# Edge masks of dense graph attention: seeded into PSUM by ScalarE instead of added by TensorE and VectorE

**Profiler page.** One profiled execution on the slowest core, in us unless ns is written; L12 is line 12 of the kernel. 1 busy time (PEld: TensorE's weight loads), 2 busy tenths in 40 slices (PEclk: granted clock), 3 DMA queues, 4 the chain that ended last, 5 costly groups with the idle time before them and its releaser, 6 DMA issues.

```text
span 842.1 us, 22919 instructions
## 1 busy us (share of the span) xinstructions
PE 759.0 (90%) x8798; PEld 654.6 (78%) x8798; DVE 742.9 (88%) x914; ACT 494.8 (59%) x1013; POOL 255.0 (30%) x206
## 2 busy tenths in 40 slices
PE   0278999999999999999998688899999999999996
PEld 0166777777777777777775467899999999999996
DVE  6785999999999999999994548999999999999971
ACT  4879667677676776776774251535545544545534
POOL 4772000000000000000000320655665765765756
PEclk9999999999999999999999799999999999999999
DMA  9821223123132132131131612223343342342400
GB/s 261 264 78 80 81 92 144 78 107 126 78 126 107 78 138 95 78 156 78 78 156 79 249 66 79 79 81 100 146 162 94 149 162 93 150 162 92 152 7 11
DMA packets 17661, 96.63 MB, mean 115 GB/s; under 512 B 2610, under 2 KB 8860, under 8 KB 11100
## 3 DMA queue, kind: packets, MB, share of 16 engines
q1 hardware_dynamic: 14572, 90.02, 28.1%
q0 software_dynamic: 3056, 6.17, 2.9%
HBM read 51.55 MB, written 44.63 MB: 114 GB/s over the span
## 4 chain that ended last, share of the span: by engine, by line
PE 72%; DVE 12%; issue 10%; ACT 5%; DMA 1%; DVEq 1%; POOL 0%; POOLq 0%; ACTq 0%; PEldq 0%; PEld 0%
PE bank L1303 18%; PE bank L1292 16%; PE bank L1131 14%; PE bank L1121 6%; PE bank L1160 5%; DVE oh_key L908 5%; PE bank L1158 5%; DVE kT L845 3%; PE bank L1289 3%; PE bank L1255 2%; ACT kT L550 1%; PE bank L1260 1%; PE bank L1098 1%; DVE junk L755 1%; ACT qT L539 1%
## 5 line engine op out<-in xcount | busy, mean ns | idle before, releaser
L489 POOL TENSOR_TENSOR sm<-sm,mbc 128x768 f32<-128x768 f32 x100 | 174.3, 1776 | 98.0 <-ACT mbc L710 98.0
L1131 PE MATMUL bank<-wsb,hvb 128*128 128x512 f32 (+1 forms) x350 | 165.2, 577 | 13.7 <-DVE kT L845 12.5
L1158 PE MATMUL bank<-oh_key,oh_lo 128*128 128x100 bf16 x1600 | 170.5, 208 | 1.9 <-ACT wst L614 1.9
L1160 PE MATMUL bank<-oh_key,oh_lo 128*128 128x50 bf16 x3200 | 170.8, 187 | 0.0
L1160 PEld LDWEIGHTS bank<-oh_key,oh_lo 128*128 128x128 bf16 x3200 | 163.8, 97 | 1.1
L1292 PE MATMUL bank<-qT,kT 128*128 (+1 forms) x1250 | 161.4, 278 | 1.2 <-DVEq L180 1.2
L1158 PEld LDWEIGHTS bank<-oh_key,oh_lo 128*128 128x128 bf16 x1600 | 155.8, 97 | 7.7 <-issue 5.5
L1292 PEld LDWEIGHTS bank<-qT,kT 128*128 128x128 f32 x1250 | 157.6, 195 | 3.9 <-DVEq L180 1.3
L1303 PE MATMUL bank<-vals,sm 128*128 128x129 f32 x1250 | 155.0, 281 | 0.0
L1303 PEld LDWEIGHTS bank<-vals,sm 128*128 128x128 f32 x1250 | 151.0, 196 | 0.1
L596 ACT COPY wsb<-bank 128x512 f32<-128x512 f32 (+1 forms) x175 | 88.0, 553 | 106.5 <-PE bank L1121 106.5
(11 more groups left out here) (125 smaller groups left out, 740.8 us busy)
## 6 DMA issues: line engine op xcount, KB each, us to landing
gt<-gst SPq DMA_DIRECT2D x25, 1600.0 KB, 5.6
gl_sb<-gt SPq DMA_DIRECT2D x25, 1600.0 KB, 6.7
records<-rec SPq DMA_DIRECT2D x1, 2015.0 KB, 8.2
out<-res SPq DMA_DIRECT2D x24, 64.0 KB, 1.5
src_i<-in_src SPq DMA_DIRECT2D x1, 403.0 KB, 5.8
w_in<-in_edge_weight SPq DMA_DIRECT2D x1, 403.0 KB, 6.3
dst_i<-in_dst SPq DMA_DIRECT2D x1, 403.0 KB, 6.8
dstn_i<-in_dst_next SPq DMA_DIRECT2D x1, 403.0 KB, 7.1
```

The source lines that it names most:

```text
L489: pool.tensor_tensor(part, part, top, ALU.subtract).then_inc(sub_done, 1)
L1131: T.matmul(ps(6 + at)[:, 0:n], hvb[:, w, :], wsb[:, at, 0:n], start=True, stop=True).then_inc(l0_mm, 1)
L1158: T.matmul(cells, lo, oh_key[:, u, m, 0:2 * KEYS, i], start=True, stop=False, skip_group_check=True)
L1160: ins = T.matmul(cells[:, KEYS:2 * KEYS], lo, oh_key[:, u, m, (1 + w) * KEYS:(2 + w) * KEYS, i], start=False, stop=w == 2, skip_group_chec ...
```

**Starting point.**

| what | value |
|---|---|
| time, median of 3 runs | 850.38 us (849.42 to 850.85) |
| the profiled execution: its time, its span | 843.88 us, 842.1 us |
| busy share of the span: TensorE, VectorE, ScalarE, GpSimd | 90%, 88%, 59%, 30% |
| 560 to 800 us (19 tiles of the attention): TensorE, VectorE, ScalarE, GpSimd busy | 239.92, 228.44, 116.01, 149.83 us |
| granted TensorE clock in that stretch | 1.00 |
| mask addition L991, groups of 6 blocks, of 8 | 952 ns, 1226 ns |
| maximum L1042 | 3620 ns |
| mask row by ScalarE, L683 | 1575 ns |
| exponential L714 of 8 blocks | 1042 ns |

**Reference program.**

```python
q = h @ Wq + bq;  k = h @ Wk + bk;  v = h @ Wv + bv
logits = jnp.sum(q[dst] * k[src], axis=-1) / d ** 0.5
m = segment_max(logits, dst)
ex = jnp.exp(logits - m[dst])
alpha = ex / segment_sum(ex, dst)[dst]
agg = segment_sum(alpha[:, None] * v[src], dst)
out = x + elu(agg + h @ Ws + bs)
```

**Patch.** ScalarE writes the mask of every group, the ReLU of -STEEP times gl, into the group's PSUM banks (`seed`) after VectorE has read the group before out of them. TensorE accumulates the scores on that (start=False); the queries are projected with a negative scale, so PSUM holds mask minus score, and VectorE's `mask` subtracts PSUM from gl. The mask products, the bf16 mask, the negative identity and the lifts go. 16 small products ahead of the stage write all four banks once (`primed`). ScalarE's and VectorE's orders within a step change, and the product with ones moves ahead of group 3's scores.

```diff
-            def mark_absent(t, v, turn):
-
+            def seed(t, v, turn, g):
+
+                a, n = SG[g][0], min(SG[g][1], NT - SG[g][0])
                 act.wait_ge(gl[v], turn * 16 + 16)
-                if not isinstance(t, int) or t >= 2:
-                    act.wait_ge(s_ready, (t - 1) * NSG)
-                nc.scalar.activation(absent[:, v % 2, LIFTED:], gl_sb[:, v, LIFTED:NT * P], ACT.Relu, scale=-STEEP).then_inc(absent_ready, 1)
+                act.wait_ge(masked, t * NSG + g + 1)
+                nc.scalar.activation(score_bank(g)[:, 0:n * P], gl_sb[:, v, a * P:(a + n) * P], ACT.Relu,
+                                     scale=-STEEP).then_inc(seeded, 1)
...
             def act_step(t, v, turn):
-                if not live(t - 1) and live(t + 2):
-                    mark_absent(t + 2, (v + 2) % RING, turn + (v + 2) // RING)
+                def next_seed(g):
+                    if live(t + 1):
+                        seed(t + 1, (v + 1) % RING, turn + (v + 1) // RING, g)
+
+                if live(t):
+                    seed(t, v, turn, 2)
+                    seed(t, v, turn, 3)
                 if live(t - 1):
...
                     nc.scalar.copy(mbc[:, w % 2, :], ps(7)[:, 0:P]).then_inc(mbc_ready, 1)
-                    for g, (a, n) in enumerate(SG):
+                for g, (a, n) in enumerate(SG):
+                    if g == NSG - 1 and live(t - 3):
+                        elu(t - 3, (v - 3) % 2)
+                    if live(t - 1):
                         act.wait_ge(sub_done, 2 * NSG + s * NSG + g + 1)
                         part = sm[:, w, a * P:(a + n) * P]
                         nc.scalar.activation(part, part, ACT.Exp).then_inc(exp_done, 1)
-                        if g == NSG - 2 and live(t + 2):
-                            mark_absent(t + 2, (v + 2) % RING, turn + (v + 2) // RING)
...
+                    if g < 2:
+                        next_seed(g)
+
+            act.wait_ge(primed, 1)
+            seed(0, 0, 0, 0)
+            seed(0, 0, 0, 1)
...
             def mask(t, v, g):
                 a, n = SG[g]
                 dve.wait_ge(s_ready, t * NSG + g + 1)
-                if g < LIFT:
-                    dve.wait_ge(lifted, t * LIFT + g + 1)
                 V.tensor_tensor(twos(v, a, n).rearrange("p k d i -> p k i d"),
+                                gl_sb[:, v, a * P:(a + n) * P].rearrange("p (k i d) -> p k i d", d=P, i=2),
                                 score_bank(g)[:, 0:n * P].rearrange("p (k i d) -> p k i d", d=P, i=2),
-                                gl_sb[:, v, a * P:(a + n) * P].rearrange("p (k i d) -> p k i d", d=P, i=2),
-                                ALU.add).then_inc(masked, 1)
-
-            def lift(t, v, turn, g):
-
-                part = gl_sb[:, v, SG[g][0] * P:(SG[g][0] + SG[g][1]) * P]
-                if g == 0:
-                    dve.wait_ge(gl[v], turn * 16 + 16)
-                V.scalar_tensor_tensor(out=part, in0=part, scalar=STEEP, in1=part, op0=ALU.mult, op1=ALU.min).then_inc(lifted, 1)
+                                ALU.subtract).then_inc(masked, 1)
...
                     mask(t, v, 0)
-                if live(t + 1):
-                    lift(t + 1, (v + 1) % RING, turn + (v + 1) // RING, 0)
+                if now:
+                    mask(t, v, 1)
                 if before:
...
-                if now:
-                    mask(t, v, 1)
...
-                if live(t + 1):
-                    for g in range(1, LIFT):
-                        lift(t + 1, (v + 1) % RING, turn + (v + 1) // RING, g)
...
+            pe.wait_ge(proj_a, 2 * NC)
+            for i in range(4):
+                for j in range(4):
+                    ins = T.matmul(ps(i)[:, j * P:(j + 1) * P], ident_b[:], ident_b[:], start=j == 0, stop=j == 3,
+                                   skip_group_check=True)
+            ins.then_inc(primed, 1)
             end_stage(pe, 3)
 
             def scores(t, v, g):
                 a, n = SG[g]
-                if g == LIFT:
-                    pe.wait_ge(absent_ready, t + 1)
-                pe.wait_ge(masked, t * NSG + g + 1)
-                for b, e in ((0, 4), (4, min(n, NT - a))):
-                    if g >= LIFT:
-                        T.matmul(score_bank(g)[:, b * P:e * P], minus_b[:], absent[:, v % 2, (a + b) * P:(a + e) * P],
-                                 start=True, stop=False, skip_group_check=True)
-                    for j in range(b, e):
-                        ins = T.matmul(score_bank(g)[:, j * P:(j + 1) * P], kT[:, (a + j) * P:(a + j + 1) * P],
-                                       qT[:, bass.ds(t * P, P)], start=g < LIFT, stop=True, skip_group_check=True)
+                pe.wait_ge(seeded, t * NSG + g + 1)
+                for j in range(min(n, NT - a)):
+                    ins = T.matmul(score_bank(g)[:, j * P:(j + 1) * P], kT[:, (a + j) * P:(a + j + 1) * P],
+                                   qT[:, bass.ds(t * P, P)], start=False, stop=True, skip_group_check=True)
                 ins.then_inc(s_ready, 1)
...
                 if now:
                     scores(t, v, 2)
-                    scores(t, v, 3)
                 if before:
                     pe.wait_ge(dg_ready, t)
                     pe.wait_ge(mbc_ready, t)
                     T.matmul(ps(7)[:, 0:P], ones[:], diag[:], start=True, stop=True).then_inc(mb_ready, 1)
+                if now:
+                    scores(t, v, 3)
```

More of the change, by code:

```diff
@@ L78 @@
 NSG = len(SG)
-LIFT = 2
-LIFTED = SG[LIFT][0] * P
 RING = 4
@@ L133, in build_gnn @@
         tiny_col = sb(outer, "tiny_col", [P, 1])
-        minus_b = sb(outer, "minus_b", [P, P], BF16)
         WS_, WN_, WQ_, WK_, WV_, WX_ = range(6)
@@ L293, in build_gnn @@
         s34.close()
-        absent = hv[:].bitcast(BF16).rearrange("p t f -> p (t f)").rearrange("p (k c) -> p k c", k=2)
         gl = [sem(f"gl{k}") for k in range(RING)]
-        absent_ready, lifted, pad_ready = sem("absent_ready"), sem("lifted"), sem("pad_ready")
+        seeded, primed, pad_ready = sem("seeded"), sem("primed"), sem("pad_ready")
         s_ready, masked, mx_ready, mt_ready, m_ready, dg_ready, mb_ready, mbc_ready = (
@@ L695, in _, with elu @@
                 nc.scalar.activation(qT[:, cols], pair(2)[:, 0:CW], ACT.Identity, bias=bcol[:, 3:4],
-                                     scale=float(D) ** -0.5).then_inc(proj_a, 1)
+                                     scale=-float(D) ** -0.5).then_inc(proj_a, 1)
                 if d + 2 < NC:
                     root(d + 2)
-                if d in (1, 3):
-                    mark_absent(d // 2, d // 2, 0)
             end_stage(act, 3)
-            def act_step(t, v, turn):
-                if not live(t - 1) and live(t + 2):
-                    mark_absent(t + 2, (v + 2) % RING, turn + (v + 2) // RING)
+            def elu(d, u):
+                part = neg[:, u, :]
+                act.wait_ge(pre_ready, 2 + d + 1)
+                act.wait_ge(out_ready, d + 1)
+                nc.scalar.activation(part, pre[:, u, :], ACT.Relu, scale=-1.0).then_inc(elu_exp, 1)
+                nc.scalar.activation(pos[:, u, :], pre[:, u, :], ACT.Relu).then_inc(pos_ready, 1)
+                act.wait_ge(elu_exp, 3 * d + 1)
+                nc.scalar.activation(part, part, ACT.Exp, scale=-1.0).then_inc(elu_exp, 1)
+                act.wait_ge(elu_exp, 3 * d + 2)
+                nc.scalar.activation(part, part, ACT.Identity, bias=-1.0).then_inc(elu_exp, 1)
+            def act_step(t, v, turn):
+                def next_seed(g):
[4 more added lines that the diff above has]
+                    seed(t, v, turn, 3)
                 if live(t - 1):
@@ L801, in _ @@
             V.tensor_copy(ident_b[:], ctab[:, P:2 * P]).then_inc(s_id, 1)
-            V.tensor_scalar(minus_b[:], ctab[:, P:2 * P], -1.0, None, ALU.mult).then_inc(s_id, 1)
             dve.wait_ge(s_sum, LN_ACT)
@@ L967, in _ @@
             end_stage(dve, 2)
-            V.tensor_scalar(bcol[:, 3:4], bcol[:, 1:2], float(D) ** -0.5, None, ALU.mult).then_inc(s_qb, 1)
+            V.tensor_scalar(bcol[:, 3:4], bcol[:, 1:2], -float(D) ** -0.5, None, ALU.mult).then_inc(s_qb, 1)
             inverse(0)
@@ L982, in _ @@
                                 ALU.add).then_inc(proj_v, 1)
-            V.memset(score_bank(NSG - 1)[:, (NT - SG[-1][0]) * P:SG[-1][1] * P], 0.0).then_inc(pad_ready, 1)
             end_stage(dve, 3)
@@ L1042, in dve_step @@
                     V.tensor_reduce(mx[:], twos(v, 0, NTP).rearrange("p k d i -> p d k i"), AXY, ALU.max).then_inc(mx_ready, 1)
-            dve.wait_ge(pad_ready, 2)
-            for g in range(LIFT):
-                lift(0, 0, 0, g)
+            dve.wait_ge(pad_ready, 1)
             for t in range(LOOP_FROM):
@@ L1066, in _ @@
             fast = pe.value_load(flag[0:1, 0:1], min_val=0, max_val=1)
-            pe.wait_ge(s_id, 3)
+            pe.wait_ge(s_id, 2)
             def turn_features(from_, to):
```

**Effect.** Change in run time: -2.4%.

| | before | after |
|---|---|---|
| time, median (lowest to highest) | 850.62 us (849.42 to 851.91) | 830.16 us (829.15 to 831.47) |
| ratio after/before, 95% interval | | 0.9759 [0.9739, 0.9779] |
| period of one query tile | 12.65 us | 11.80 us |

The kernel became 20.5 us faster. The profiled execution of before (843.88 us) was 6.7 us under its median, and ahead of the last projections, where the change only takes out the making of the negative identity, the two profiles differ by 8.3 us (first key projection at 476.16 and 484.44 us). The period of the kernel before, with the step shown in the earlier trace rows at 705.64 us, ends at

A forecast was written before the change was run, and what follows sets the result against it. The prediction took TensorE's unbroken chain to bound the last stage at 12.65 us a tile. Saving 0.77 us on some 22 tiles (17 us), less about 1 us for filling the pipeline, gave 834 us, range 827 to 845.

The forecast's parts named there:

- TensorE bounds the stage, and without the products it needs about 11.78 us a tile: Last stage, 25 query tiles: TensorE's unbroken chain sets the 12.65 us period; without mask products it needs about 11.78 us.
- The 0.87 us a tile are the products' and the short stalls' in front of them: TensorE's chain: mask products hold it 0.87 us a tile, with short stalls on VectorE in front of them.
- VectorE falls to about 9 us and can't be the bound: VectorE, last stage: without lifts of 3.7 us a tile it falls to about 9 us and can't be the bound.
- Seeds take about 3.5 us of ScalarE a tile and group 1's makes TensorE wait 0.1 us: ScalarE's four seeds: about 3.5 us a tile; group 1's ends at 6.05 us, TensorE wants it at 5.95.
- Filling the pipeline costs about 1 us: Start of the last stage: seed and round trip, against lifts gone, cost about 1 us.
- The sum: Whole kernel: 0.77 us saved on some 22 tiles is 17 us, less about 1 us filling; 850.4 - 16 = 834.
- Strongest way to slower, ScalarE's order making TensorE wait twice a tile: Seeds into PSUM outlast such exponentials; TensorE waits 1.3 us a tile, period 13.1, time 861 us; chance of slower 0.08.

**Why the prediction was right, and which step of it missed.**

The main cause of the 20.5 us: two things held TensorE's period of 12.65 us a tile, one behind the other, and the change takes away both. The mask products filled 0.7 us of TensorE a tile; and VectorE added the mask to group 1 only after the column maximum, the diagonal and the denominator, which wait for TensorE's transpose, while the scores of group 3 need group 1's PSUM banks. With the products alone left out, the period fell to 12.4 us only and the time to 844.6 us (7.1 us less). With that one mask addition moved up too, the period was 11.80 us and the time 830.1 us, all of the gain, with the lifts still on VectorE and no seeds. And with products put back into the changed kernel, in its new order, the time was 848.0 us and the period 12.50 us. Each without the other brings little, both together some 20 us: 0.85 us a tile over 22 periods, and some 2 us at the two ends of the stage. The kernel before shows the second of the two only as a short wait, group 1's mask addition and then group 3's first weight load (start us, duration us, and in brackets the idle time before it and what ended it):

```profile
712.12 0.95 DVE L991 TENSOR_TENSOR sm<-bank,gl_sb 128x768 f32<-128x768 f32 x1
...
713.12 0.10 PEld L1289 LDWEIGHTS bank<-hv,minus_b 128*128 128x128 bf16 x1 [0.16 <-DVE sm L991]
```

(The old kernel with its lifts and products and only the order changed was not tried; the new order with products is the 848.0 us run, about 3 us under before.)

Point by point:

- *TensorE bounds the stage, and without the products it needs about 11.78 us a tile.* Right: 11.80 us, an unbroken TensorE chain.
- *The 0.87 us a tile are the products' and the short stalls' in front of them.* This step missed. It took the time that the products filled for time that would come free with them. A wait lay beneath: from the transpose through the column maximum, the diagonal, the denominator and group 1's mask addition to the scores of group 3. It ran beside the products and so showed, in the kernel before, only as 0.16 us of idle in front of group 3's first weight load. Without products, and with or without lifts, it let no more than about 0.3 us a tile go; the other 0.57 us came with the reordering in the change, to which the prediction gave nothing. That the total came out near is luck in this step: the change happens to hold both, and the part that was not foreseen brought two thirds of the gain a tile.
- *VectorE falls to about 9 us and can't be the bound.* The fall is right (175.61 us in 240, 8.6 us a tile), but it wasn't needed: with lifts the period was 11.80 us too. What mattered on VectorE was the order. Leaving out the lifts alone brought 3 us, with the period unchanged.
- *Seeds take about 3.5 us of ScalarE a tile and group 1's makes TensorE wait 0.1 us.* Three at 0.797 and one at 0.902 us are 3.3 us, and ScalarE was busy 7.8 us a tile where 8.5 was said (the terms give 8.0). The wait didn't come. The second seed ended 5.6 us after the product with the diagonal began (708.50 to 714.11 us), against 6.05 as estimated, though the terms given (4.16 us to the exponential, 0.07 by which a seed outlasts the wait that it fills, 0.85 and 0.84) come to 5.9 only. TensorE wanted it 5.85 us after that product, when the weight loads of group 1 began, against 5.95: some 0.24 us were left.
- *Filling the pipeline costs about 1 us.* It cost nothing: from the last projection's addition to the first values it took 31.39 us before and 31.06 us after. With the lifts alone left out it took 30.61 us, with products and lifts left out and no seeds 26.90 us, in the old order and in the new; so the seeds' round trip costs some 4 us at the start, about what the products and lifts had cost there. The stage before the attention became 0.9 us shorter (30.60 to 29.67 us from its first key projection to that addition): before, ScalarE wrote two mask rows in it, and the two rounds of projections that held one took 6.72 and 6.54 us in the chain, against 6.10 us for one that held none. The sum had no term for that.
- *Strongest way to slower, ScalarE's order making TensorE wait twice a tile:* no trace shows it; TensorE waited for no seed in the steady state.

The sum was 16 us for a measured 20.5 us: 0.77 us on 22 tiles less 1 us for the filling. From the first step of values to the last, which holds two tiles, there are indeed 22 periods, first before, then after:

```profile
538.15 2.83 PE bank L1303 x24
...
816.85 5.89 PE bank L1303 x50
```

```profile
545.17 2.83 PE bank L1293 x24
...
804.91 5.89 PE bank L1293 x50
```

They took 278.70 and 259.74 us, so 19.0 us came from the periods (0.86 us each). The rest lies at the ends: 0.9 us in the projections, 0.3 us in the filling and 0.9 us from the last step of values to the end of the span (25.25 and 24.39 us).

**What to carry to other kernels.**

When work is to leave the engine that bounds a stage, ask what ran beside it: a wait on another engine that the work hid comes to light when it goes, and then only part of the time comes free: 0.28 us a tile of the 0.85 us that came with both. Look on the other engine for instructions that are ready early but stand, in program order, behind some that wait for the bounding engine, and move them ahead; here moving two lines was worth 13 to 14 us once the products were gone. An engine that is 95% busy need not be the bound: taking 3.7 us of VectorE's work a tile away left the period as it was, and part of its busy time was waiting that shrank when the order changed.

**What the runs showed of the hardware.**

A lift, an elementwise operation of VectorE on SBUF, has two lengths: 0.95 us, and about 2.8 us where GpSimd's subtractions run. In the timeline of the kernel before:

```profile
703.28 6.97 POOL L489 TENSOR_TENSOR sm<-sm,mbc 128x768 f32<-128x768 f32 x4 [2.87 <-ACT mbc L710]
...
708.28 2.79 DVE L1001 SCALAR_TENSOR_TENSOR gl_sb<-gl_sb 128x768 f32<-128x768 f32 x1
```

The lift ends at 711.07 us, 0.82 us after GpSimd's last subtraction (710.25), almost as if it had begun only then. The mask addition just ahead of it, with one input in PSUM, took its usual 0.95 us beside the same subtractions. So some 1.8 us of VectorE's busy time a tile was waiting. The Trainium skill, page "SBUF — State Buffer", section "Who interferes with whom", says that a VectorE instruction with two SBUF inputs contends with a GpSimd instruction that reads SBUF. The traces agree: 2.79 us beside 0.95 us. In the kernel without products and with group 1's mask addition moved up, a lift took 1.11 us on average, where before it took 1.84 us; so the lifts had room in an 11.80 us period.

ScalarE's seed into PSUM took 797 ns, its exponential of the same width in SBUF 846 ns. The Trainium skill, page "ScalarE: Activation LUTs", section "Step-by-step: what each stage is for", says that ScalarE writes PSUM faster than SBUF. The 797 and 846 ns agree in direction, but the two functions differ, so no run here isolates it.
